# Reordering two tiles' int8 feed-forward steps around a round boundary in a macaron layer

## The edit

At the start of a main round the first feed-forward step is applied to both tiles before either is normalized and transposed. At the end of it the second step is split in its halves, and the first tile's quantization is put between the two tiles' Wo projections. The split halves keep the row scales in statistics columns 20 and 21 instead of one column of the block at 24. The call `quant_next(... + 1, rnd)` goes ahead of the Wo projections.

```diff
-        if pro:
-            for il, (tile, key) in enumerate(res):
-                emit_ln2_u2t(tile, key, il)
         else:
             quant_next(rnd - n_pro_rounds, rnd)
             for il, (tile, key) in enumerate(res):
                 emit_ffn_apply(tile, key, FQB(il), slc=(18 + il, f"stq{il}"),
                                altp=True)
-                emit_ln2_u2t(tile, key, il)
+        for il, (tile, key) in enumerate(res):
+            emit_ln2_u2t(tile, key, il)
...
         if not pro:
-            for il, (tile, key) in enumerate(res):
-                emit_wo(il, tile, key)
             quant_next(rnd - n_pro_rounds + 1, rnd)
-            for il, (tile, key) in enumerate(res):
-                SB_[0] = 24
-                emit_ffn(tile, key)
-                SB_[0] = 0
-                mrnd = rnd - n_pro_rounds
-                gi = mrnd * rt + il
-                b.step("sync", lambda e, gi=gi, tile=tile: e.dma_start(
-                    y_d[gi * 128:(gi + 1) * 128, :], tile),
-                    reads=[key], writes=[f"Y{gi}"], dma_sem="dO")
+            mrnd = rnd - n_pro_rounds
+            emit_wo(0, res[0][0], res[0][1])
+            SB_[0] = 24
+            emit_ffn_quant(res[0][0], res[0][1], slc=(20, "stq20"))
+            SB_[0] = 0
+            emit_wo(1, res[1][0], res[1][1])
+            SB_[0] = 24
+            emit_ffn_apply(res[0][0], res[0][1], slc=(20, "stq20"))
+            b.step("sync", lambda e, gi=mrnd * rt, tile=res[0][0]: e.dma_start(
+                y_d[gi * 128:(gi + 1) * 128, :], tile),
+                reads=[res[0][1]], writes=[f"Y{mrnd * rt}"], dma_sem="dO")
+            emit_ffn_quant(res[1][0], res[1][1], slc=(21, "stq21"))
+            emit_ffn_apply(res[1][0], res[1][1], slc=(21, "stq21"))
+            SB_[0] = 0
+            b.step("sync", lambda e, gi=mrnd * rt + 1, tile=res[1][0]:
+                   e.dma_start(
+                y_d[gi * 128:(gi + 1) * 128, :], tile),
+                reads=[res[1][1]], writes=[f"Y{mrnd * rt + 1}"], dma_sem="dO")
```

## The program it belongs to

```python
x = x + 0.5 * ffn(layernorm(x), rhs)      # per-row int8 quantization, int8 matmul, rescale
x = x + attn(layernorm(x), ...)           # gated linear attention: q, k, v, gate, scan, g, Wo
x = x + 0.5 * ffn(layernorm(x), rhs)
```

## Where the time went without the edit

| what | value |
|---|---|
| time, median of 2 runs | 3123.64 us (3123.18 to 3124.1) |
| the profiled execution, its own time | 3108.69 us |
| its span, slowest core | 3107.1 us |
| TensorE matmul busy | 1583.4 us (51%) |
| VectorE busy | 1067.8 us (34%) |
| ScalarE busy | 513.6 us (17%) |
| GpSimd busy | 478.3 us (15%) |
| mean granted TensorE clock | 0.764 |
| chain that ended last, main shares | PE 46%, DVE 18%, issue 8%, ACT 7%, DMA 5% |
| granted clock, Wo matmuls of first tile, of second tile (one round) | 0.86, 1.00 |
| granted clock, tile 0's apply at the end of that round, tile 0's apply at the start of the next | 0.62, 1.00 |
| q/k projection, first block of 24 matmuls, following blocks | 4.57 us, 2.62 us |

### Its profile

The page is one execution under the profiler, slowest core; times in us unless marked ns, Lnnn a source line. Parts: engine busy times, 40 slices in busy tenths (PEclk is TensorE's granted clock), DMA queues, the critical chain, the costliest instruction groups (busy, mean ns, idle before and its releaser), DMA issues.

```text
span 3107.1 us, 25047 instructions; the slowest of 8 cores (3090.0 to 3107.1 us)
## 1 busy us (share of the span) xinstructions
PE 1583.4 (51%) x7145; PEld 872.5 (28%) x7218; DVE 1067.8 (34%) x2471; ACT 513.6 (17%) x1117; POOL 478.3 (15%) x979
## 2 busy tenths in 40 slices
PE   1101433535575366536654754575476536645754
PEld 1000212222333143214322332333143314323332
DVE  2613142324324432442343243324432442343053
ACT  0011112121212121111112121212121111212021
POOL 0003453001012102201210131012102201310130
PEclk9998666666787678768776877787677768776877
DMA  2443433111130213023101311230213013111310
GB/s 61 133 125 125 146 122 102 41 54 54 55 108 1 68 55 108 28 68 109 55 30 39 108 55 34 88 109 1 68 55 108 28 41 109 55 34 36 107 55 14
DMA packets 104456, 216.73 MB, mean 70 GB/s; under 512 B 16480, under 2 KB 41072, under 8 KB 104320
## 3 DMA queue, kind: packets, MB, share of 16 engines
q1 hardware_dynamic: 71072, 107.10, 10.8%
q0 software_dynamic: 28928, 92.30, 9.2%
q10 hardware_dynamic: 4320, 15.73, 1.6%
HBM read 189.89 MB, written 25.17 MB: 69 GB/s over the span
## 4 chain that ended last, share of the span: by engine, by line
PE 46%; DVE 18%; issue 8%; ACT 7%; DMA 5%; DVEq 4%; POOL 2%; SPq 1%; ACTq 0%; POOLq 0%
PE PF L502 14%; PE PF L770 5%; PE PP L480 4%; PE PF L395 4%; DVEq L141 4%; PE PA L480 3%; PE PO L395 2%; DMA WH<-wgh 2%; DVE YSC L739 2%; PE PA L646 2%; PE PO L672 2%; PE PP L523 2%; PE PT L427 2%; DVE U2TL L436 2%; ACT U2TH L433 1%
## 5 line engine op out<-in xcount | busy, mean ns | idle before, releaser
L385 PE MATMUL PT<-IDFB,T1SC 128*128 128x128 bf16 x176 | 25.7, 300 | 511.4 <-DVE T1SC L372 493.4
L502 PE MATMUL PF<-WH,U2TH 128*128 128x512 bf16 x570 | 167.3, 435 | 226.9 <-DMA WH<-wgh 100.8
L603 DVE TENSOR_TENSOR KHT<-KT,EXX 128x128 f32<-128x128 f32 x80 | 23.4, 292 | 540.0 <-ACT EXX L599 539.7
L461 POOL DMA_DIRECT2D WL<-wvl x64 | 33.9, 537 | 903.1 <-PE PA L480 903.0
L427 PE MATMUL PT<-IDF,YSC 128*128 128x128 f32 x176 | 47.8, 427 | 232.2 <-ACT YSC L421 162.8
L385 PEld LDWEIGHTS PT<-IDFB,T1SC 128*128 128x128 bf16 x176 | 15.3, 126 | 528.4 <-issue 528.4
L502 PE MATMUL PF<-WL,U2TH 128*128 128x512 bf16 x608 | 155.6, 402 | 0.4 <-DMA WL<-wgl 0.4
L502 PEld LDWEIGHTS PF<-WH,U2TH 128*128 128x128 bf16 x608 | 62.8, 107 | 316.2 <-issue 266.9
L631 POOL TENSOR_TENSOR QX<-QTE,QMASK 128x128 f32<-128x128 f32 x256 | 103.6, 437 | 292.9 <-DVE QTE L625 292.9
L502 PE MATMUL PF<-WH,U2TL 128*128 128x512 bf16 x608 | 143.6, 379 | 0.0
L395 PE MATMUL PF<-QFFN,UQT 128*128 128x512 bf16 x341 | 118.2, 521 | 2.4 <-issue 2.4
(11 more groups left out here) (213 smaller groups left out, 3339.5 us busy)
## 6 DMA issues: line engine op xcount, KB each, us to landing
WH<-wvh SPq DMA_DIRECT2D x88, 256.0 KB, 4.3
WL<-wvl POOLq DMA_DIRECT2D x64, 256.0 KB, 5.2
WL<-wgl POOLq DMA_DIRECT2D x64, 256.0 KB, 6.8
WH<-wgh SPq DMA_DIRECT2D x64, 256.0 KB, 9.4
WL<-wol POOLq DMA_DIRECT2D x64, 256.0 KB, 7.0
WH<-woh SPq DMA_DIRECT2D x64, 256.0 KB, 9.6
XR<-x ACTq DMA_DIRECT2D x22, 512.0 KB, 8.1
WH<-wkh SPq DMA_DIRECT2D x88, 128.0 KB, 3.0
```

The costliest lines, as they stand in the source:

```text
L461: b.step(loq, lambda e, dt=dt, nw=nw, lo_d=lo_d, cb=cb: e.dma_start(WL[:, cb + dt * nw:cb + (dt + 1) * nw], lo_d[dt * 128:(dt + 1) * 128, :]),
L502: la=(ci == 2 and dt == 7): e.matmul(PF[:, nb * 512:(nb + 1) * 512], xop[:, dt * R + i * 128: dt * R + (i + 1) * 128], wop[:, dt * D + nb ...
```

## Timing with the edit

Change in run time: -1.8%.

The changed kernel takes 3066.04 us (median of 11 runs), against 3123.64 us before: ratio 0.9817, 95% interval 0.9789 to 0.9845, so about 57 us (48 to 66 us) or 1.8% faster. Runs in which one die ran at a lower clock than the other, in either kernel, are left out of every ratio here.

What follows compares the result with a forecast made beforehand. No single engine was taken as full; the waits that end last set the round boundary. Round end 1 us plus round start 4.3 us, about 5.3 us, times eight rounds gave 42 us less: 3082 us, range 3060 to 3112 us.

Steps and rivals of the forecast that it cites:

- The round start loses 4.3 us: Start of the next round: with both applies first, 33.0 us against 37.3 us, the two normalization chains staying serial.
- The quantization between the two Wo projections does not hide under the second one: Round end: tile 0's 15.1 us quantization stays bare, since the second projection's copies queue behind it on VectorE and ScalarE.
- The round end nets 1 us: Round end: 29.2 us becomes about 30 us, but the apply matmuls save about 2 us; net 1 us less per round.
- the forecast's 4.4 us in front of it: Round end before the change: first term of 4.4 + 9.7 + 15.1 = 29.2 us, ahead of the projection's 9.7 us.
- the forecast's way to the other side: Gate and q/k projections: TensorE stays at lower clock, seven blocks of 4.6 not 2.6 us, adding 14 us per round.

## Review

### Why the prediction was right

The forecast was 3082 us (3060 to 3112 us), 42 us faster; it came to 3066 us, about 57 us faster (48 to 66 us), in the range and below its middle. The mechanism held at both places, but the saving was forecast too small.

**The main cause.** The change removes no work. TensorE busy time is 1583 us before and 1587 us after. It shortens the serial chain between rounds in two places. At the start of a round the stretch from tile 0's rescale (the multiplication that ends its apply) to the last transposed part of both tiles fell from 37.7 to 33.2 us, since tile 0's rescale and update (2.6 us) now run while TensorE does tile 1's apply, and that apply runs at the full clock (about 1.9 us). At the end of a round the stretch from the first tile's residual add to its second-step rescale fell from 36.9 to 34.2 us: tile 0's apply follows a dense projection and gets clock 1.00 instead of 0.64, which gives 2.3 us; the first transposes and part of the operand copies of the second projection go under the quantization, 1.5 us; and that projection, now behind a wait, takes 12.4 us instead of 11.4 us. In the traces the parts add up: with the start of the round alone changed the mean span fell by 26.6 us, with the end alone by 24.3 us (time 3087.0 us, ratio 0.990), with both by 52.3 us.

**"The round start loses 4.3 us; the two chains stay serial, tile 0's rescale and update go off the chain."** Right: 4.5 us, and with that half alone 4.5 us too. Filler matmuls that kept the clock up in the old order brought tile 1's part from 6.7 to 4.8 us, which separates the clock's 1.9 us from the 2.6 us that only the new order gives.

**"The quantization between the two Wo projections does not hide under the second one, because the copies stand behind it in the queues."** Right: TensorE waits there for nearly all of the 16.6 us between tile 0's residual add and the projection's first matmul. With the copies issued ahead of the quantization the projection ran under it and the kernel took 2985.3 us (ratio 0.957). It was the queues' order, not the data.

**"The round end nets 1 us."** This term was mis-sized: it is 2.7 us, and 2.9 us with that half alone. The forecast had 15.1 us for the quantization, 3 us for the copies behind it and 11.9 us for the projection, 30.0 us in place of 29.2 us, and 2 us saved by the apply. Measured as means over all rounds, 29.3 us became 28.8 us and the apply saved 2.3 us. The copies were the term that was off: the first matmul came 16.6 us after the residual add and not 18.1 us, because the first OFTH copy went under the quantization and the second half's copies under the first matmuls. The projection was 0.5 us slower than forecast (12.4 us). The 9.7 us that the forecast took for it before are its last 44 matmuls; all 48 take 11.4 us, and the rest lay in the forecast's 4.4 us in front of it, so the sum was not hurt. Filler matmuls in the old order, with nothing moved, brought the stretch with the apply from 22.8 to 20.7 us and the kernel to 3098.6 us (ratio 0.992), so the faster apply is the clock's doing.

**What the forecast left out.** The gate and q/k stretches behind the normalizations became 0.86 us longer per round, about 7 us in all. The gate's 24 matmuls take 4.96 us instead of 4.55 us (granted clock 0.55 instead of 0.60), the first q block is 0.2 us longer, and about 0.2 us is a longer wait for the v projection's weights. With the start of the round alone changed the gate is slow too (5.08 us). That the one longer thin stretch of TensorE work before it lowers its clock is argued from this and was not tested by itself. It is the mild form of the forecast's way to the other side (seven blocks at the lower clock, 3190 us): only the first of the blocks starts slow, 4.79 us against 4.57 us in one round, and the following ones keep 2.62 us.

In sum 4.3 + 1 = 5.3 us per round were forecast and 4.5 + 2.7 - 0.9, about 6.4 us with rounding and the small rest, came. So the two errors, 1.7 us too little at the round end and 0.9 us left out behind it, partly cancelled.

### What to carry to other kernels

With two tiles per round, emit for one tile the instructions of the other's next stage only after asking what stands ahead of them in every queue they use: moving the quantization alone kept TensorE waiting for most of 16.6 us, and issuing four small copies, with their transposes, before it gave another 2.4% of the time (0.982 to 0.957). When a stage of few matmuls follows a long wait, read its granted clock and see whether it can follow a dense stage instead; here the same 16 matmuls took 5.6 us behind a wait of 15 us and 3.6 us behind a projection. Then look at which stage now stands behind the wait, since it pays: here the moved projection lost 1.0 us. Reading the chain between two stages with the granted clock of each of them gives the size of such a change better than busy shares do.

### What was not expected of the hardware

Matmuls with an unused result made a kernel faster. With 68 of them per main round in one 15 us wait the time fell from 3124.35 to 3098.56 us, and with 50 of them around the transposes at the round start to 3091.05 us; four f32 transposes of 128x128 there took 0.64 us instead of 1.10 us. Fillers that stop short of the work did not help it: in the changed kernel, fillers that ended about 4.5 us before the projection, with only eight transposes in between, left it as slow at its start as no fillers did (granted clock 0.72 in its first 3 us).
